# Five score banks, a narrower first group, paired transposes and ScalarE inverses in a fused transformer kernel

**Profile.** How to read it: one execution, slowest core, us unless ns; L and a number is a source line. 1 busy time by engine, 2 the same in 40 slices (tenths; PEclk the granted TensorE clock), 3 DMA queues, 4 the chain that set the end, 5 groups by cost and what they waited for, 6 DMA issues and landing times.

```text
span 64.4 us, 2463 instructions; the slowest of 8 cores (63.8 to 64.4 us)
## 1 busy us (share of the span) xinstructions
PE 53.3 (83%) x1023; PEld 37.5 (58%) x1023; DVE 48.8 (76%) x132; ACT 47.4 (74%) x141; POOL 17.6 (27%) x38
## 2 busy tenths in 40 slices
PE   0899948697999999999889898939999999799400
PEld 0335625273874865757357785839689799645100
DVE  1239029599899899995999999988997965985640
ACT  2513997989458999680998688683929889997940
POOL 5700162400368059300022600220600078002000
PEclk9999999999999999999999999999999999999998
DMA  0477597100000000000000000000000000000121
GB/s 0 141 192 147 116 313 313 64 0 0 15 5 0 0 0 10 0 10 0 0 0 0 10 0 0 10 0 10 0 10 0 0 10 0 0 0 0 44 76 44
DMA packets 1722, 2.48 MB, mean 39 GB/s; under 512 B 176, under 2 KB 1200, under 8 KB 1712
## 3 DMA queue, kind: packets, MB, share of 16 engines
q1 hardware_dynamic: 1568, 2.07, 11.5%
q10 hardware_dynamic: 144, 0.26, 1.1%
HBM read 2.07 MB, written 0.26 MB: 36 GB/s over the span
## 4 chain that ended last, share of the span: by engine, by line
PE 48%; DVE 19%; ACT 17%; issue 6%; DMA 5%; DVEq 0%
PE ps L1010 9%; PE ps L977 8%; DMA raw<-angles 5%; PE ps L988 5%; PE ps L1050 5%; PE ps L924 5%; DVE nmax L703 5%; ACT mag L335 4%; DVE nmax_offset L703 3%; PE ps L1031 3%; DVE prob_T L713 3%; PE ps L1044 2%; PE ps L937 2%; ACT sq L335 2%; PE ps L956 2%
## 5 line engine op out<-in xcount | busy, mean ns | idle before, releaser
L713 DVE STREAM_TRANSPOSE prob_T<-prob 128x480 f32<-128x480 f32 (+1 forms) x20 | 12.5, 659 | 0.1
L874 PE MATMUL ps<-ident_b 128*128 128x512 bf16 x29 | 10.7, 446 | 1.9 <-POOL ident_b L243 1.9
L335 ACT ACTIVATE prob<-ps 128x480 f32<-128x480 f32 (+1 forms) x14 | 8.1, 580 | 2.3 <-PE ps L988 2.1
L703 DVE TENSOR_REDUCE nmax<-ps 128x3 fp32r<-128x480 f32 (+1 forms) x14 | 8.8, 654 | 0.4 <-PE ps L977 0.3
L1010 PE MATMUL ps<-v_heads,prob_T 128*32 128x36 f32 x560 | 7.4, 202 | 1.0 <-issue 1.0
L1010 PEld LDWEIGHTS ps<-v_heads,prob_T 128*32 128x32 f32 x560 | 6.3, 110 | 3.0 <-issue 1.9
L988 PE MATMUL ps<-nmax,ident_r 128*128 128x480 f32 (+1 forms) x14 | 6.5, 464 | 0.7 <-DVE nmax L703 0.5
L335 ACT ACTIVATE prob<-ps,nmax_offset 128x160 f32<-128x160 f32 x18 | 5.8, 396 | 1.5 <-DVE nmax_offset L703 1.5
L335 ACT ACTIVATE ln_var<-mv,const_col 128x1 f32<-128x1 f32 (+1 forms) x17 | 4.7, 290 | 2.5 <-DVE mv L628 2.4
L977 PE MATMUL ps<-rope,q_heads 32*128 32x160 f32 (+4 forms) x128 | 5.6, 304 | 0.5 <-ACT q_heads L335 0.5
L874 PEld LDWEIGHTS ps<-ident_b 128*128 128x128 bf16 x29 | 3.1, 112 | 4.2 <-POOL ident_b L243 1.9
(11 more groups left out here) (99 smaller groups left out, 112.9 us busy)
## 6 DMA issues: line engine op xcount, KB each, us to landing
late_sb<-late SPq DMA_DIRECT2D x1, 640.0 KB, 6.9
cos_sin<-tables SPq DMA_DIRECT2D x1, 512.0 KB, 5.7
qkv_sb<-qkv SPq DMA_DIRECT2D x1, 358.0 KB, 3.8
raw<-angles ACTq DMA_DIRECT2D x1, 256.0 KB, 3.5
out<-x SPq DMA_DIRECT2D x4, 64.0 KB, 1.6
xt<-x SPq DMA_DIRECT2D x2, 64.0 KB, 3.1
xt<-x SPq DMA_DIRECT2D x1, 128.0 KB, 3.7
```

The lines of the kernel that those rows point to most:

```text
L335: return nc.scalar.activation(*a, **k)
L703: v.tensor_reduce((nmax_offset if (g, i) in OFFSET else nmax)[:, g, i, 0:n], SCORE_BANK[i][:, 0:n * cs].rearrange("p (j c) -> p j c", c=cs ...
L713: v.transpose(dst, src).then_inc(turned, 1)
L874: mm(bank.rearrange("p (b n) -> p b n", b=4), ident_b[:, :], ident_b[:].unsqueeze(1).to_broadcast([P, 4, P]), start=True, stop=True)
```

**Starting point.**

| what | us |
|---|---|
| time, median of 3 runs (lowest to highest) | 66.2 (66.03 to 66.22) |
| the profiled execution's own time | 66.22 |
| its span on the slowest core | 64.4 |
| TensorE matmuls busy | 53.3 (83%) |
| VectorE busy | 48.8 (76%) |
| ScalarE busy | 47.4 (74%) |
| GpSimd busy | 17.6 (27%) |

**Task.**

```python
def spectral(x):            # theta, phi: 128x128
    real = x @ cos(theta + theta_noise)
    imag = x @ sin(phi + phi_noise)
    return sqrt(real * real + imag * imag)

x = x + 0.5 * spectral(layernorm(x))

n = layernorm(x) * ln1_g + ln1_b
q, k = rope(n @ wq), rope(n @ wk)
s = q @ k.T / sqrt(8), only where 0 <= i - j <= 128
h = x + (softmax(s) @ (n @ wv)) @ wo
n = layernorm(h) * ln2_g + ln2_b
y = h + (silu(n @ w1) * (n @ w3)) @ w2
x = x + y

out = x + 0.5 * spectral(layernorm(x))
```

**Modification.** The score banks become a ring of five (`RING`): step 4g + i uses bank (4g + i) mod 5, so a mask waits for the exponential five steps back. The first group's four blocks are packed into 384 columns in place of 512, with two maxima and two shifts for each bank. All twenty steps use `shift`, and none the bias. Seven transposes take two quads in one instruction (`turn2`). In tiles 0 to 2 ScalarE inverts the sums of the weights by a logarithm and an exponential; tile 3 keeps VectorE's reciprocal. VectorE copies the first centred tile in place of ScalarE. The unused matmuls fall from 29 to 14, and the orders of all engines are written anew; of these the diff below shows VectorE's from the second group on and TensorE's from the second group's weighing on. ScalarE's list takes `den_ln` and `den_exp` of a tile behind its weighing, has `sigmoid_exp(0)` only behind the last exponential of attention (before: between those of the last two groups), and GpSimd's moves the four residual sums and the normalisations.

```diff
+FIRST_ENDS = (64, 128, 256, 384)
...
-OFFSET = ((2, 0), (2, 2), (3, 0), (3, 2), (4, 0), (4, 2))
-
-
-def handed_back(g, i):
-
-    return QUADS * g + i + 1 - sum(o <= (g, i) for o in OFFSET)
+ACT_SUMS = 3
...
@@ -139,7 +136,11 @@
 
         ps = ctx.enter_context(nc.psum_tensor("ps", [P, 8, 512], FP32))
         S0, S1, S2, S3, OUT_BANK, TURN_BANK, X, Y = (ps[:, i, :] for i in range(8))
-        SCORE_BANK = (S0, S1, S2, S3)
+        RING = (S0, S1, S2, S3, OUT_BANK)
+
+        def score_bank(g, i):
+
+            return RING[(QUADS * g + i) % len(RING)]
...
-        CHAIN_BANK = (OUT_BANK, TURN_BANK, Y, S0)
-        GATE_BANK = (X, X, S1, S3)
+        CHAIN_BANK = (X, TURN_BANK, Y, S1)
+        GATE_BANK = (S0, S0, S2, S3)
...
-            return GROUPS[g], (P if g == 0 else WIN)
+            return GROUPS[g], (FIRST_ENDS if g == 0 else tuple(WIN * (m + 1) for m in range(len(GROUPS[g]))))
+
+        def even_parts(g):
+
+            if g == 0:
+                return (0, 2, FIRST_ENDS[0], 0), (2, 2, P, FIRST_ENDS[1])
+            return (0, len(GROUPS[g]), WIN, 0),
...
 
             def exp(g, i):
-                act.wait_ge(shifted, handed_back(g, i))
+                act.wait_ge(shifted, QUADS * g + i + 1)
                 if g > 0:
                     act.wait_ge(turned, QUADS * (g - 1) + i + 1)
-                blocks, cs = layout(g)
-                n = len(blocks) * cs
-                activation(prob[:, i, 0:n], SCORE_BANK[i][:, 0:n], ACT.Exp).then_inc(exp_done, 1)
-
-            def exp_blocks(g, i):
-                act.wait_ge(max_done, QUADS * g + i + 1)
-                act.wait_ge(turned, QUADS * (g - 1) + i + 1)
-                blocks, cs = layout(g)
-                for m in range(len(blocks)):
-                    part = slice(m * cs, (m + 1) * cs)
-                    ins = activation(prob[:, i, part], SCORE_BANK[i][:, part], ACT.Exp, bias=nmax_offset[:, g, i, m:m + 1])
-                ins.then_inc(exp_done, 1)
+                n = layout(g)[1][-1]
+                activation(prob[:, i, 0:n], score_bank(g, i)[:, 0:n], ACT.Exp).then_inc(exp_done, 1)
 
             def centred_weights():
                 act.wait_ge(spec_c_mm, 1)
                 activation(spec_c[:], MEAN_BANK[:, 0:2 * P], ACT.Copy).then_inc(spec_c_ready, 1)
+
+            def den_ln(t):
+                act.wait_ge(weighed, QUADS * (t + 1))
+                oT = CHAIN_BANK[t][:, 0:HEADS * (HD + 1)].rearrange("p (h e) -> p h e", h=HEADS)
+                activation(rden[:, t], oT[:, :, HD], ACT.Ln).then_inc(den_lns, 1)
+
+            def den_exp(t):
+                act.wait_ge(den_lns, t + 1)
+                activation(rden[:, t], rden[:, t], ACT.Exp, scale=-1.0).then_inc(den_act, 1)
 
             def attn_T(t):
...
+            def centred_x():
+                dve.wait_ge(xc_mm, 1)
+                v.tensor_copy(xc[:], XC_BANK[:, 0:P]).then_inc(xc_out, 1)
+
...
             def maximum(g, i):
                 dve.wait_ge(scores, QUADS * g + i + 1)
-                blocks, cs = layout(g)
-                n = len(blocks)
-                v.tensor_reduce((nmax_offset if (g, i) in OFFSET else nmax)[:, g, i, 0:n], SCORE_BANK[i][:, 0:n * cs].rearrange(
-                    "p (j c) -> p j c", c=cs), AX, ALU.max, negate=True).then_inc(max_done, 1)
+                for m, n, cs, at in even_parts(g):
+                    src = score_bank(g, i)[:, at:at + n * cs].rearrange("p (j c) -> p j c", c=cs)
+                    ins = v.tensor_reduce(nmax[:, g, i, m:m + n], src, AX, ALU.max, negate=True)
+                ins.then_inc(max_done, 1)
 
             def turn(g, i):
-                blocks, cs = layout(g)
-                n = len(blocks)
                 dve.wait_ge(exp_done, QUADS * g + i + 1)
-                j0 = blocks[0]
-                dst = prob_T[:, i, j0 * WIN:(j0 + n) * WIN].rearrange("p (j c) -> p j c", c=WIN)[:, :, WIN - cs:WIN]
-                src = prob[:, i, 0:n * cs].rearrange("p (j c) -> p j c", c=cs)
-                v.transpose(dst, src).then_inc(turned, 1)
+                n = layout(g)[1][-1]
+                at = GROUPS[g][0] * WIN
+                v.transpose(prob_T[:, i, at:at + n], prob[:, i, 0:n]).then_inc(turned, 1)
+
+            def turn2(g, i):
+
+                dve.wait_ge(exp_done, QUADS * g + i + 2)
+                n = layout(g)[1][-1]
+                at = GROUPS[g][0] * WIN
+                v.transpose(prob_T[:, i:i + 2, at:at + n], prob[:, i:i + 2, 0:n]).then_inc(turned, 2)
 
             def normalise(t):
                 dve.wait_ge(weighed, QUADS * (t + 1))
                 oT = CHAIN_BANK[t][:, 0:HEADS * (HD + 1)].rearrange("p (h e) -> p h e", h=HEADS)
-                v.reciprocal(rden[:, t], oT[:, :, HD]).then_inc(den_done, 1)
-                dve.wait_ge(den_done, t + 1)
+                if t < ACT_SUMS:
+                    dve.wait_ge(den_act, t + 1)
+                else:
+                    v.reciprocal(rden[:, t], oT[:, :, HD]).then_inc(den_dve, 1)
+                    dve.wait_ge(den_dve, t + 1 - ACT_SUMS)
                 dst = attn[:, t].rearrange("p (h d) -> p h d", h=HEADS)
                 v.tensor_tensor(dst, oT[:, :, 0:HD], rden[:, t].unsqueeze(2).to_broadcast([P, HEADS, HD]),
                                 ALU.mult).then_inc(attn_done, 1)
...
@@ -766,6 +788,7 @@
                 add_magnitude(1, t, t + 1, t + 1, x2, x3)
 
             angle_weights()
+            centred_x()
             x_stats_(0)
...
             turn(0, 3)
-            rotate(2, 1)
             maximum(1, 0)
             maximum(1, 1)
             maximum(1, 2)
             maximum(1, 3)
-            turn(1, 0)
-            turn(1, 1)
-            turn(1, 2)
-            turn(1, 3)
+            rotate(2, 1)
+            turn2(1, 0)
+            turn2(1, 2)
             normalise(0)
             maximum(2, 0)
             maximum(2, 1)
             maximum(2, 2)
             maximum(2, 3)
             residual(0)
-            turn(2, 0)
+            turn2(2, 0)
+            turn2(2, 2)
             h_stats_(0)
-            turn(2, 1)
-            turn(2, 2)
-            turn(2, 3)
             maximum(3, 0)
             maximum(3, 1)
+            maximum(3, 2)
+            maximum(3, 3)
             normalise(1)
-            maximum(3, 2)
-            turn(3, 0)
-            maximum(3, 3)
-            clamp_up(0)
+            turn2(3, 0)
+            turn2(3, 2)
+            maximum(4, 0)
             residual(1)
-            turn(3, 1)
-            h_stats_(1)
-            turn(3, 2)
-            turn(3, 3)
-            maximum(4, 0)
             maximum(4, 1)
             maximum(4, 2)
+            maximum(4, 3)
+            h_stats_(1)
             normalise(2)
-            turn(4, 0)
-            weight_up(0)
-            maximum(4, 3)
+            turn2(4, 0)
+            turn(4, 2)
             residual(2)
-            turn(4, 1)
-            turn(4, 2)
             turn(4, 3)
+            clamp_up(0)
             h_stats_(2)
-            clamp_up(1)
             normalise(3)
             norm2(2)
-            sum_x2(0)
-            weight_up(1)
-            x2_stats_(0)
+            weight_up(0)
+            clamp_up(1)
             residual(3)
             h_stats_(3)
...
             def mask(g, i):
 
-                blocks, cs = layout(g)
-                n = len(blocks)
+                bank = score_bank(g, i)
+                user = QUADS * g + i - len(RING)
                 if g == 0 and i == 0:
                     pe.wait_ge(first_made, 1)
                     pe.wait_ge(spec_c_ready, 1)
                 if g == 0 and i > 0:
                     pe.wait_ge(sq_out[0], i)
-                if g > 0:
-                    pe.wait_ge(exp_done, QUADS * (g - 1) + i + 1)
-                bank = SCORE_BANK[i]
-                if cs == P:
-                    mm(bank[:, 0:n * P], ident_b[:, :], first_mask[:].rearrange("p j c -> p (j c)"), start=True, stop=True)
+                if user == -1:
+                    pe.wait_ge(rot_out[0], 1)
+                if user >= 0:
+                    pe.wait_ge(exp_done, user + 1)
+                if g == 0:
+                    mm(bank[:, 0:FIRST_ENDS[-1]], ident_b[:, :], first_mask[:, :], start=True, stop=True)
                 else:
+                    n = len(GROUPS[g])
                     mm(corners(bank, n), ident_b[:, :], corner[:].unsqueeze(1).to_broadcast([P, n, 2, BQ]),
                        start=True, stop=True, skip_group_check=True)
...
-                blocks, cs = layout(g)
-                n = len(blocks)
                 if g == 0:
                     pe.wait_ge(ident_r_made, 1)
                 pe.wait_ge(max_done, QUADS * g + i + 1)
-                mm(SCORE_BANK[i][:, 0:n * cs].rearrange("p (j c) -> p j c", c=cs), ident_r[:, :],
-                   nmax[:, g, i, 0:n].unsqueeze(2).to_broadcast([P, n, cs]), start=False, stop=True,
-                   skip_group_check=True).then_inc(shifted, 1)
```

(254 more changed lines are left out.)

42 lines of the change are left out of this document (16 added, 26 removed).

**Predicted.** Attention was taken as bound by VectorE, with TensorE close behind. From 66.2 us, attention gave -3.0, the longer end +1.5 and the start -0.2: 64.5 us, leaned up to a predicted 64.7, range 63.0 to 66.5.

**Effect.** The kernel now needs 4.0% less time.

The kernel after takes 63.57 us (median of four runs, 63.21 to 63.67) against 66.15 us (66.03 to 66.22) for the kernel before: ratio 0.9595, 95% interval 0.9575 to 0.9616, so 2.6 us or 4% faster. The forecast was 64.7 us, between 63.0 and 66.5 us.

What follows compares the result with a forecast made beforehand.

Steps and rivals of the forecast that it cites:

- The time and the sign: Whole kernel: 64.7 us, range 63.0 to 66.5; chance 0.73 for faster by over 0.3%, 0.18 for slower by over 0.3%.
- VectorE's work as the source: Attention: VectorE, busy 7.83 of 8 us from 32 to 40 us, sets the pace and loses about 2 us of work.
- The reciprocals: Attention: three reciprocals of 0.25 us go from VectorE to ScalarE, sparing VectorE 0.7 us.
- The pairs: VectorE in attention: seven paired transposes spare seven instruction starts, perhaps 0.3 us.
- The narrower group: First group on VectorE: eight maxima and transposes lose some 0.15 us each, 1.2 us; second maxima take some back.
- A clamp and a product of the hidden layer: VectorE: one clamp and one product, 1.1 us together by their own rows, move from attention to behind it.
- The fifth bank: Attention: five banks let scores start a step earlier, filling the short holes between groups; no size given.
- The end of the weighing: End of attention: weighing that ended at 49.0 us should end near 46.
- The longer end: Behind the last weighing, 15.4 us before: hidden work of the first tiles moves there, making it 1.5 us longer.
- The shorter start: Start of the kernel: gains 0.2 us, as the centred tile no longer holds up ScalarE's table load.
- Unused matmuls: TensorE: loses 15 of at most 0.45 us, gains six shifts about that size; does not become slower than VectorE.

**Why the prediction was right about the time and wrong about the source.**

**The main cause.** The kernel is faster because the new lists of the engines and the fifth score bank together let TensorE start the next group's scores earlier, and the first group's 384 columns add to it. (A group is three or four blocks of queries; TensorE writes a mask into each score bank before it adds the scores.) With the new orders kept and only the ring put back to four banks the kernel took 64.95 us against 63.57, and its masks waited 1.6 us for exponentials of the group before, where the kernel after has no such wait. With only the first group put back to 512 columns it took 64.32 us.

Neither the lists nor the parts do it alone. The fifth bank alone in the old orders gave 66.21 us against 66.19 us for the kernel before beside it; TensorE had stood idle for only 0.4 us ahead of its masks there, so there was little to win. Bank and 384 columns together gave 65.94 us. The new orders with four banks, 512 columns, single transposes and VectorE's inverses gave 65.97 us: the weighing, TensorE's product of the weights with the values, ended 0.8 us earlier (48.2 against 49.0 us), and the end behind it was 0.6 us longer. From old to new orders, in which the shift in all steps, the fewer unused matmuls and the moved copy are counted, the gain is 0.6% without the two parts and 3.7% with them (from a ratio of 0.9966 to the kernel before to one of 0.9595). The scores of the last group start at 36.62 us in the kernel after, at 40.20 before, at 40.03 with both parts in the old orders and at 39.03 with neither in the new ones.

The Trainium skill, page "PSUM — Partial Sum Buffer", section "Engine vs sequencer instructions", states that matmuls start and complete in program order. The trace agrees: with four banks a mask that waited 0.71 us for an exponential held all of the scores listed behind it.

**The time and the sign** held: 64.7 us was forecast, between 63.0 and 66.5, and 63.57 measured. The change was 2.6 us where 1.5 had been forecast.

**VectorE's work as the source: mostly wrong.** The forecast held attention to be bound by VectorE and took about 2 us from it there, 0.7 us for three reciprocals, 1.2 us for narrower maxima and transposes and 0.3 us for paired transposes, and 1.1 us more for hidden work moved out.
- The reciprocals were worth nothing: with all of them back on VectorE the kernel took 63.50 us. VectorE waited 0.81 us for ScalarE's inverse in tile 2, more than the 0.23 us that its own took there.
- The pairs were worth nothing: with single transposes the kernel took 63.38 us, as four singles take 2.34 us and two pairs 2.30 to 2.38. The step that failed counted 0.3 us for seven starts spared, but the singles already follow each other closely: they start (2.34 - 0.65) / 3 = 0.56 us apart, each 0.09 us before the one ahead of it ends.
- The narrower group was worth 0.65 us with the new orders, about half of the 1.2 us, and 0.3 us in the old ones (65.94 us). In the new orders it acts through ScalarE too: shorter exponentials let the second group's queries be ready 0.34 us earlier. The rest shows up with a pause of TensorE ahead of the third group's scores, 0.41 us with the 512 columns, whose cause stays open.
- A clamp and a product of the hidden layer moved behind attention, 1.1 us. That was not tried alone; it is part of the new orders, which without the parts gave 0.6% in all.

VectorE's load did not decide the time of attention by itself. Fifth bank and 384 columns in the old orders took 0.9 us of its work away (30.03 to 29.15 us busy from the first maxima to the end of the weighing), and that stretch shortened by only 0.2 us (32.22 to 32.00). In the new orders VectorE had 26.92 us of work with four banks and 26.74 with five, and the stretch took 30.55 and 29.03 us.

**The fifth bank was mis-sized.** The prediction let it fill "the short holes between groups" and gave it no time. With the new orders it was worth 1.5 us by the ratios, the largest single part.

**The end of the weighing** was forecast near 46 us and came at 45.9. That is a right number by luck: 1.0 us of the sum was worth nothing and the narrower group half of what was counted, and the fifth bank, which was not counted, is about as large by the single runs as what was missing.

**The longer end** was forecast at 1.5 us and measured at 0.63 us (15.38 us behind the weighing before, 16.01 after). The direction was right. Of the 1.6 us counted on ScalarE only 0.8 us came (11.69 to 12.47 us busy there); TensorE's net 0.7 us came out at 0.6 (10.80 to 11.36).

**The shorter start** of 0.2 us, from a copy taken off ScalarE, did not reach attention: the first scores began between 15.23 and 15.64 us on the eight cores before, and between 15.20 and 15.67 after.

**Unused matmuls.** The forecast gave the 15 fewer of them no gain of time of their own. That was right as far as was tried: without 15 of them the kernel before was faster in no run (66.37 us at best, against 66.27).

What stays open is which of the moved lines in the new lists matter most. TensorE's traces point to two: the second group's scores now stand ahead of the last projection, and those of groups 3 and 4 ahead of the weighing of tiles 1 and 2 (the first group being group 0). VectorE's list is a rival that no run separates from them: VectorE was busy for 6.87 of 7.21 us between the first maxima of groups 0 and 1 and for 6.11 of 6.20 between those of groups 3 and 4, and the new list moves a rotation out of the one stretch and a clamp, among others, out of the other; they now take 5.44 and 4.66 us.

**What to carry to other kernels.**

Here one more buffer paid only with lists that let TensorE run ahead, and those lists paid little without it and the narrower group: try such parts together before dropping either. Before counting work taken from a full engine as time, look at when the next group's first instruction starts, since work that returns as a wait elsewhere is no gain. For instructions that follow each other closely, take their cost from the distance of their starts, not from the mean duration.

**What the runs showed of the hardware.**

A VectorE transpose of 480 columns takes 0.65 us by its own row, but four in a row take 2.34 us, as each starts 0.09 us before the one ahead of it ends; one of 960 columns takes 1.18 us, and two of them 2.30 to 2.38 us. Joining two saved the kernel no time. The Trainium skill, page "VectorE: DVE Perf Modes", section "The TRN2 errata — SBUF-src ops pay a fixed extra latency per instruction", says that a single large tile pays this latency once and many small ones pay it each; between these two sizes the runs show next to nothing of it, 2.34 us for four small ones against 2.30 and 2.38 for two large ones. ScalarE's logarithm and exponential of the 16 sums of each row took 0.18 and 0.21 us, together more than the 0.23 us of VectorE's reciprocal in tile 2, without the wait between the engines.
